# Two more dense tiles in each of three attention layers, and new places for the row scatters

### What is the reference?

```python
# x: [8192, 128] float32; adj: [8192, 8192] int32, symmetric with self loops,
# about 0.2% of the entries set, so a node has some 17 neighbours
h = relu(layernorm(x)); x = x + layer0(h, adj)   # attention: softmax over neighbours, @ h, elu
h = relu(layernorm(x)); x = x + layer1(h, adj)   # the same; weights under 1e-4 dropped, times the degree
h = relu(layernorm(x)); x = x + layer2(adj, h)   # attention without a projection
h = relu(layernorm(x)); x = x + layer3(h, adj)   # maximum over the neighbours
# layers 0 to 2, with s and t = rows of h (or of h @ W) times the two halves of a:
e = leaky_relu(s[:, None] + t[None, :], 0.2); e = where(adj > 0, e, -big)
out = softmax(e, axis=1) @ h
```

### What was edited?

The dense tiles of the three layers go from 20, 16 and 20 to 22, 18 and 22, so the sparse ones go from 44, 48 and 44 to 42, 46 and 42. The scatter of each finished row, which came behind the first 6 gathers of the unit three later together with all rows finished up to there, now stands between two gathers of a unit, by the slot in which the row is ready. In the third layer the plain store of a row and its scatter come 3 slots sooner.

```diff
@@ -79,7 +79,7 @@
 
 
 
-    ND = (20, 16, 20)
+    ND = (22, 18, 22)
     NS = tuple(T - n for n in ND)
     D0 = tuple(sum(ND[:l]) for l in range(4))
     S0 = tuple(sum(NS[:l]) for l in range(4))
@@ -131,6 +131,7 @@
     takes_in = [{quad_slot(l, a, 15) + 2: a for a in range(ND[l])} for l in range(3)]
     slots_of = [max(last_unit_slot(l) + 7, input_slot(l, ND[l] - 1) + 10) for l in range(3)]
     chunks_to = [[sum(len(chunks_in[l].get(j, ())) for j in range(k)) for k in range(slots_of[l] + 2)] for l in range(3)]
+    wide_slot = [{a: k for k, a in inputs_in[l].items()} for l in range(3)]
     BANKS = 3
     RING = 6
     assert ND[0] >= max(ND)
@@ -913,6 +914,12 @@
                         code_rows[:, x_.o, :], None, codes,
                         bass.IndirectOffsetOnAxis(idx_all[:, x_.n, R_OUT:R_OUT + 1], 0)).then_inc(code_in[x_.o], 16)
 
+                def ready_slot(x_):
+
+                    if isinstance(x_, Wide):
+                        return wide_slot[x_.l][x_.a] + (8 if x_.l < 2 else 6)
+                    return SLOTS_A_UNIT * x_.u + (12 if x_.l < 2 else 9)
+
                 pool.wait_ge(idx_first, 32)
                 for l in range(3):
                     if l:
@@ -926,13 +933,16 @@
                     for u in range(NS[l]):
                         if u == 4 and l == 0:
                             pool.wait_ge(idx_rest, 32)
-                        x_ = Gathered(l, u)
-                        gather(x_, range(min(FIRST, x_.cap)))
-                        upto = row_no[l]["gathered", u - 3] + 1 if u > 2 else 0
-                        for y_ in order[out_to:upto]:
-                            scatter(y_)
-                        out_to = max(out_to, upto)
-                        gather(x_, range(FIRST, x_.cap))
+                        x_, fetched = Gathered(l, u), 0
+                        while out_to < T and ready_slot(order[out_to]) // SLOTS_A_UNIT + 1 <= u:
+                            due = ready_slot(order[out_to])
+                            if due // SLOTS_A_UNIT + 1 == u:
+                                upto = min(x_.cap, FIRST + due % SLOTS_A_UNIT * x_.cap // SLOTS_A_UNIT)
+                                gather(x_, range(fetched, upto))
+                                fetched = max(fetched, upto)
+                            scatter(order[out_to])
+                            out_to += 1
+                        gather(x_, range(fetched, x_.cap))
                         for a in code_at:
                             if code_at[a] == u:
                                 if a == 0:
@@ -1173,7 +1183,7 @@
                     for x_ in (row_at(l, k, 8), wide_at(l, k, 5)):
                         if x_:
                             row_features(x_)
-                    for x_ in (row_at(l, k, 12), wide_at(l, k, 9)):
+                    for x_ in (row_at(l, k, 12), wide_at(l, k, 9)) if l < 2 else (row_at(l, k, 9), wide_at(l, k, 6)):
                         if x_:
                             keep_row(x_)
                     exponentials(l, k)
```

### Where does the old version spend its time?

One profiled execution on the slowest core, in us unless ns is written; L12 is line 12 of the kernel. 1 busy time (PEld: TensorE's weight loads), 2 busy tenths in 40 slices (PEclk: granted clock), 3 DMA queues, 4 the chain that ended last, 5 costly groups with the idle time before them and its releaser, 6 DMA issues.

```text
span 5382.4 us, 58686 instructions
## 1 busy us (share of the span) xinstructions
PE 2557.9 (48%) x14293; PEld 1748.2 (32%) x14293; DVE 3253.1 (60%) x8631; ACT 2498.9 (46%) x5219; POOL 3299.9 (61%) x3427
## 2 busy tenths in 40 slices
PE   3433343069888864777777398888800000000000
PEld 1111111036666652555555266665600000000000
DVE  5888888378888866898898476666621121212221
ACT  6666665057777754767666177666600000000000
POOL 0000000577777767777777677777767777777776
PEclk7666666579988985888888689989955555555555
DMA  8888885354444435444443454444432222222222
GB/s 343 327 326 339 325 328 227 102 137 137 126 126 130 129 98 138 111 110 113 109 111 97 112 135 130 126 128 129 114 58 58 58 60 59 60 60 60 61 61 55
DMA packets 412484, 741.60 MB, mean 138 GB/s; under 512 B 100518, under 2 KB 339370, under 8 KB 404019
## 3 DMA queue, kind: packets, MB, share of 16 engines
q1 hardware_dynamic: 255220, 452.32, 24.3%
q0 software_dynamic: 110912, 239.54, 18.6%
q10 hardware_dynamic: 46088, 46.68, 2.5%
HBM read 622.41 MB, written 115.80 MB: 137 GB/s over the span
## 4 chain that ended last, share of the span: by engine, by line
POOL 51%; issue 25%; DVE 12%; PE 6%; ACT 3%; DMA 2%; DVEq 0%; ACTq 0%; SPq 0%; POOLq 0%
POOL region L905 27%; POOL region L955 19%; PE banks L1295 3%; POOL table L898 3%; PE banks L1283 1%; POOL out L949 1%; POOL sorted_records L878 1%; DVE found L1363 1%; DVE left_or_z L1368 1%; DVE agg L1582 1%; PE banks L1268 1%; PE banks L1267 1%; DMA new<-x 1%; DVE lst L1442 1%; DVE ids L1447 1%
## 5 line engine op out<-in xcount | busy, mean ns | idle before, releaser
L905 POOL DMA_INDIRECT region<-table,region x1991 | 1932.2, 970 | 615.5 <-issue 604.4
L955 POOL DMA_INDIRECT region<-table,region x1073 | 1022.0, 952 | 328.7 <-issue 326.6
L1295 PE MATMUL banks<-region,eq_or_turned 128*128 128x128 f32 x7168 | 1077.0, 306 | 161.1 <-ACT eq_or_turned L1144 159.8
L1295 PEld LDWEIGHTS banks<-region,eq_or_turned 128*128 128x128 f32 x7168 | 966.4, 214 | 288.2 <-ACT eq_or_turned L1144 264.0
L1736 DVE TENSOR_REDUCE agg<-region 128x128 f32<-128x2176 f32 (+15 forms) x64 | 265.6, 4150 | 1153.6 <-DMA region<-table,region 1153.6
L1655 DVE CUSTOM_DVE_ANT_0 region<-banks,region 128x512 f32<-128x512 f32 x896 | 605.1, 684 | 164.8 <-ACT region L1115 163.0
L1144 ACT ACTIVATE eq_or_turned<-banks 128x512 f32<-128x512 f32 x896 | 503.7, 592 | 413.3 <-PE banks L1283 410.5
L878 POOL DMA_INDIRECT sorted_records<-region,rank_u x64 | 63.8, 997 | 988.7 <-DVE rank_u L1499 969.5
L1193 ACT ACTIVATE region<-row 128x128 f32<-128x128 f32 x64 | 19.8, 309 | 1394.7 <-DMA row<-kept 1394.7
L1115 ACT ACTIVATE region<-banks 128x512 f32<-128x512 f32 x896 | 531.6, 599 | 214.3 <-PE banks L1268 208.4
L1283 PE MATMUL banks<-ident,region 128*128 128x128 f32 x3584 | 564.5, 299 | 26.9 <-DVE region L1679 25.8
(11 more groups left out here) (184 smaller groups left out, 3282.7 us busy)
## 6 DMA issues: line engine op xcount, KB each, us to landing
region<-adj SPq DMA_DIRECT2D x64, 4096.0 KB, 12.6
region<-masks SPq DMA_DIRECT2D x576, 128.0 KB
region<-table,region POOLq DMA_INDIRECT x3064, 2.5
masks<-region SPq DMA_DIRECT2D x320, 128.0 KB
kept<-new ACTq DMA_DIRECT2D x192, 130.0 KB
row<-kept SPq DMA_DIRECT2D x192, 130.0 KB, 2.1
codes<-row ACTq DMA_DIRECT2D x64, 256.0 KB, 7.5
region<-table SPq DMA_DIRECT2D x3, 4224.0 KB, 22.5
```

The source lines that it names most:

```text
L905: nc.gpsimd.indirect_dma_start(gath[x_.g][:, k, :], None, table[x_.l], bass.IndirectOffsetOnAxis(idx_all[:, x_.n, k:k + 1], 0)).then_inc(g ...
L955: nc.gpsimd.indirect_dma_start(gath_last[n % 2][:, k, :], None, table[3], bass.IndirectOffsetOnAxis(idx_all[:, n, k:k + 1], 0)).then_inc(g ...
L1295: last = nc.tensor.matmul(acc_ps, w_eT[:, q % 2, j * P:(j + 1) * P], w_h[:, 4 * c + j, 0:F], start=(c == 0 and j == 0), stop=(c == QUADS - ...
```

### How fast was the old version?

| | |
|---|---|
| median of 3 runs | 5385.07 us (5381.29 to 5387.67) |
| the profiled execution: time | 5384.49 us |
| its span | 5382.4 us |
| busy: PE, DVE, ACT, POOL | 48%, 60%, 46%, 61% of the span |
| chain that ended last | POOL 51%, issue 25%, DVE 12%, PE 6%, ACT 3%, DMA 2% |
| queue of POOL (software) | 110912 packets, 239.54 MB |

### What happened to the run time?

Run time stayed within half a per cent, down by 0.33%.

The kernel takes 5368.67 us (median of 7 runs, 5359.80 to 5377.57) against 5385.43 us before (7 runs). The ratio is 0.9967, with a 95% interval of 0.9957 to 0.9977: faster by 17 us, where 85 us were forecast. 5368.67 us lies above the forecast range.

The account below looks back on a forecast made before the run. The prediction took POOL to bound the attention layers, closely followed by the other engines. Gains of 30, 20 and 30 us in layers 0, 1 and 2 plus 5 us for places and stores made 85 us: 5300 us, range 5255 to 5345.

Parts of the forecast that it names:

- That POOL bounds the attention layers: Attention layers: POOL is the limit at 1.27 us a gather; 110 gathers fewer give at most 140 us, less 3 us.
- That DVE could take 30 us more in layer 1: Layer 1: two more dense tiles give DVE 30 us more, 854 of 912 us, so 20 of 48 us are gained.
- That TensorE would hold layers 0 and 2 back: Layers 0 and 2: a further dense tile costs PE 30 us, 60 us a layer, so each gains about 30 us.
- 46 us less 20 us: Layers 0 and 2: 46 us shortening plus 60 us PE work exceeds some 85 us of PE idle time by 20 us.
- That the new places and the sooner stores bring 5 us: New scatter places and sooner stores mostly take waits off DVE, not off POOL; counted as 5 us gained.
- The rival, that scatters at their rows' own slots hold the gathers back: Scatters hold POOL's gathers, 2 us for each of 192 rows; with full dense work about 5420 us; slower given 0.04.
- The other half of that rival: All three layers: PE and DVE become the limit, the full dense work within the rival's about 5420 us; slower given 0.04.

### Why the gain was 17 us and not 85 us

**The main cause: DVE sets the pace of layer 1 after the change, and two more dense tiles gave it more work than fits beside the fewer gathers.** Its work in the layer rose from 847 to 874 us, and the layer took 1043.2 us instead of 1022.3 us. With 16 dense tiles put back in layer 1 alone, the kernel took 5346.38 us instead of 5368.67 us and the layer 1027.5 us. With all 18 tiles, but half of the features left out of the weighing and summing of the sparse tiles of this layer, which takes 130 us off DVE and leaves the other engines their work, the layer took 979.6 us. POOL was then back at its old rate: over 600 us in the middle of the layer it did 464 operations before the change, 430 after it, and 460 with DVE relieved. In the layer of that kernel it was busy for 739 us, spent 222 us between one operation and the next, and waited for only 19 us.

**That POOL bounds the attention layers, at 1.26 to 1.27 us a gather, with 110 gathers less to do.** The price and the count held for the kernel as a whole (973 ns and 0.3 us, 1991 to 1881 gathers). The bound held for the most part in layers 0 and 2 and failed in layer 1. Over the same 600 us of layer 1, POOL's 464 operations at 1.26 us are 585 us before the change, and DVE was busy for 531 us. A full POOL row doesn't show that the next engine has room.

**That DVE could take 30 us more in layer 1 and still leave 20 of 48 us of gain.** This is the step that failed. The work was sized rightly: 27 us measured in the layer. What was wrong was the time in which DVE could do it. The forecast took a window of 960 us out of the layer and let DVE be busy for 824 + 30 us of the 940 us left, 91%. The same stretch after the change, from 34 us behind the start of the layer to 28 us before its end, has that work to 1 us and is 981 us long, 87% busy:

```profile
2057.00:3038.00 981.00, 737.97 (x4199) 537.42 (x4198) 853.29 (x2159) 703.20 (x1577) 693.74 (x692) 0.84 0.41 104
```

In the middle of the layer DVE was busy 530.7 us of 600 before the change and 530.2 us after it, 88% both times. Its idle time in the whole layer, 175 us before and 169 us after, hardly shrank when more work came; it only changed its causes: waits for ScalarE's scores went from 8 to 45 us, waits for gathers from 32 to 10 us, and 31.5 us at the start are a wait for the new layer's data. That 88% is a ceiling of DVE in this order of slots is an inference from these two kernels; no run raised DVE's work further to test it. In place of the 20 us forecast to be gained 21 us were lost, which is 41 of the 63 us by which the profiled executions miss the forecast gain of 85 us.

**That TensorE would hold layers 0 and 2 back, at 30 us for a further dense tile, which leaves 30 us of gain in each.** A tile cost 12 us of busy time in layer 0 (770.9 to 795.7 us for two) and 13 us in layer 2 (726.4 to 753.3 us). Part of a tile's 36 to 38 us before was spent at the lower of the clock's two levels (1.2 and 2.4 GHz): the mean granted clock was 0.86 and 0.88 of full in those layers before, and 0.90 and 0.94 after. So this term was too large by more than half. TensorE still had 48 us of idle time ahead of its score matmuls in layer 0, and 40 us in layer 2 (84 and 86 us before). By the forecast's own figures, 46 us less 20 us, each layer would moreover have got 26 us and not 30. That the layers came out at -19 us and, over six kernels with this layer 2, at -20 to -26 us, near the forecast, is luck: losses that it didn't have took the place of TensorE's. In layer 0 POOL waited 24 us instead of 4 us with the gathers of codes, whose place is worked out from the pace of the dense tiles and came a unit too soon for one of them, and 30 us instead of 22 us for rows. With the gathers of codes put half a unit later, layer 0 took 921.9 us instead of 932.1 us, and POOL's waits for rows rose to 41 us. POOL waits for DVE in both, and why DVE is late there stays open. In layer 2 the new places cost 10 us.

**That the new places and the sooner stores bring 5 us.** They cost. Alone, with the old numbers of tiles, they made the kernel slower by 8 us (ratio 1.0017, 1.0007 to 1.0027), with layer 2 at 881.0 us instead of 870.7 us: DVE lost its 80 us of waits for a row buffer and got 166 us more of waits for gathers, and POOL stood idle for 38 us ahead of its scatters instead of 29 us. From there the two more dense tiles brought layer 2 down by 37 us, of the 46 us that 36 gathers are worth; where the other 9 us went stays open. The forecast rightly said that these waits were DVE's and not POOL's, and should then have counted nothing for them.

**The rival, that scatters at their rows' own slots hold the gathers back.** The forecast priced it at 2 us for each of 192 rows, which is 384 us and more than its 5420 us holds. Measured, POOL's waits for rows ahead of its scatters in the three layers went from 48 to 132 us, 0.4 us a row. In the trace it still looks convincing: 86 us of these waits in layer 1, 15 us before. But they shrank to 20 us with 16 tiles and to 16 us with DVE relieved, the places being the same, and placing the scatters of layer 1 half a unit later left 77 us of them, took 8 us off the layer and 13 us off the kernel. So they are for the most part the sign of a POOL that is early, and the place is 8 to 13 us of the cause. The other half of that rival, that TensorE and DVE become the limit in all three layers, came true for DVE in layer 1. TensorE is not the limit there: with DVE relieved it did the same work in 64 us less.

The Trainium skill, page "VectorE: DVE Perf Modes", section "The perf-mode tier table (the rule you actually need)", says that `tensor_reduce` has only its slowest mode and that fp32 `tensor_tensor` has no faster one either. The traces agree as far as they go: with half of the columns the sum went from 3787 to 1953 ns and the weighing from 2247 to 1184 ns in the middle of layer 1. This shows that their time follows their columns; which mode ran, the traces don't show.

### What carries over to other kernels?

Before moving work from a full engine to another, look at the middle of each stage for the second engine: one that is busy 88% there, with its work in an order fixed by slots, may have nothing left, and its share in the whole stage (83% here) hides that. New waits of the relieved engine say where it meets the others, not that the place of its instruction is at fault; take work off the suspected engine and see whether they go, and check that nothing else got cheaper with it. Schedules computed from a pace (here the code gathers) move when the pace does, and have to be looked at again.

### What did the runs show of the hardware that was not expected?

Gathers get longer while DVE does a threshold operation. In layer 1 after the change, the 259 gathers that ran at the same time as a threshold operation (line 1689, 512 fp32 columns of a dense tile's weights) took 1050 ns in the mean and up to 1484 ns. The other 417 took 954 ns and at most 1078 ns. With 64 columns to each threshold the gathers of the layer took 955 ns in the mean, and in layer 2, which has no threshold, they take 955 ns too. A gather's mean of 970 ns over the whole kernel hides this.

TensorE's granted clock rose as it got more to do in less time: from 0.88 to 0.94 of full in layer 2, where its matmuls went from 4481 to 4929 and its idle time from 145 to 91 us. The transpositions of the dense tiles, 11% more of them (3584 to 3968), took only 1% more busy time, 564.5 to 571.3 us, as a mean one fell from 299 to 284 ns:

```profile
L1283 PE MATMUL banks<-ident,region 128*128 128x128 f32 x3584 | 564.5, 299 | 26.9 <-DVE region L1679 25.8
```

```profile
L1293 PE MATMUL banks<-ident,region 128*128 128x128 f32 x3968 | 571.3, 284 | 10.5 <-DVE region L1689 10.3
```
